# Attention results computed transposed on two column halves, with small rings for mixed values and results

### Which function is being tuned?

```python
mix_v  = top-2 of (x @ Ws) per token and head, sigmoid weights, over 8 experts
v      = einsum('bthe,bted->bhtd', mix_v, einsum('btc,edc->bted', x, Wv))
scores = einsum('bhid,bhjd->bhij', q * DH ** -0.5, k)     # 16 heads, DH = 64
probs  = softmax(scores)
attn   = einsum('bhij,bhjd->bihd', probs, v)
res    = einsum('bthe,bthd,efd->bthf', mask_o, attn, Wo)  # mask_o: top-2 of 8
x      = x + gb * res.sum(axis=2)
```

### What was edited?

The two operands of probabilities times values change places: the values of a head (128x64) are loaded as weights and the transposed probabilities (128x256) stream past, which gives the result transposed, 64 channels by 256 tokens. The even head of a pair goes to partitions 0 to 63 of O, the odd one to 64 to 127. A pair is done in every second slot. ScalarE copies the result of four heads to `oT`; a new step, `face`, turns it back with four 128x128 transposes into X, and ScalarE copies that to `attn`, now a ring of two parts of four heads. `PTs` has four buffers instead of two. `V2` becomes a ring of four parts of 512 columns instead of eight such parts, with a semaphore for each. Some steps of the plan move by half a slot to two slots.

```diff
-        V2 = sb("V2", [P, 2, 32, DH])
+        V2 = sb("V2", [P, 4, 512])
-        PTs = sb("PTs", [P, 2, 2, L])
+        PTs = sb("PTs", [P, 4, 2, L])
+        oT = sb("oT", [P, 2, L])
-        attn = sb("attn", [P, 2, H, DH])
+        attn = sb("attn", [P, 2, 2, 4 * DH])
...
-        plan(1.0, ("A2b", "store", 1, 3), scalar=2.5)
-        plan(2.5, ("A2b", "read", 1))
+        plan(1.0, ("A2b", "face", 1, 3), scalar=1.5)
+        plan(2.0, ("A2b", "store", 1, 3))
+        plan(3.5, ("A2b", "read", 1))
+        for part in range(3):
+            plan(5.0 + 4 * part, ("A2a", "face", 0, part), scalar=5.5 + 4 * part)
+        plan(17.0, ("A2a", "face", 0, 3), scalar=17.5)
+        plan(22.5, ("A2a", "face", 1, 0))
+        plan(25.0, ("A2a", "face", 1, 1), scalar=25.5)
+        plan(29.0, ("A2a", "face", 1, 2))
...
         for part in range(4):
-            plan(5.5 + 4 * part, ("A2a", "store", 0, part))
-        for part in range(3):
-            plan(21.5 + 4 * part, ("A2a", "store", 1, part))
+            plan(6.0 + 4 * part, ("A2a", "store", 0, part))
+        plan(23.5, ("A2a", "store", 1, 0))
+        plan(26.0, ("A2a", "store", 1, 1))
+        plan(29.5, ("A2a", "store", 1, 2))
...
+                elif name == "face":
+                    s, part = a
+                    fill(b, s_oa, lag, 4 * s + part + 1)
+                    pe.wait_ge(s_ot.sem, s_ot.at(k, 4 * s + part + 1))
+                    for it in range(2):
+                        for n in range(2):
+                            last = nc.tensor.transpose(X[:, it * L + n * P:it * L + (n + 1) * P], oT[:, n, it * P:(it + 1) * P], ident)
+                    last.then_inc(s_of.sem, 1)
...
-            def attend(k, i):
-                s, h = divmod(i, H)
-                if h == 0:
+            def attend(k, n):
+                s, pair = divmod(n, H // 2)
+                if pair == 0:
                     pe.wait_ge(s_v[s].sem, s_v[s].at(k, 64))
-                if i % 4 == 0:
-                    pe.wait_ge(s_oa.sem, s_oa.at(k, i // 4))
-                pe.wait_ge(s_pt.sem, s_pt.at(k, i + 1))
-                for it in range(2):
-                    for jt in range(2):
-                        o = ((h % 4) * 2 + it) * DH
-                        last = nc.tensor.matmul(O[:, o:o + DH], PTs[:, i % 2, jt, it * P:(it + 1) * P],
-                                                v[:, s, jt * H + h, :], start=(jt == 0), stop=(jt == 1))
-                last.then_inc(s_pv.sem, 1)
+                if n % 2 == 0:
+                    pe.wait_ge(s_ot.sem, s_ot.at(k, n // 2))
+                pe.wait_ge(s_pt.sem, s_pt.at(k, 2 * n + 2))
+                for jt in range(2):
+                    for e in range(2):
+                        last = nc.tensor.matmul(O[e * DH:(e + 1) * DH, n % 2 * L:(n % 2 + 1) * L], v[:, s, jt * H + 2 * pair + e, :],
+                                                PTs[:, (2 * n + e) % 4, jt, :], start=(jt == 0), stop=(jt == 1))
+                last.then_inc(s_pv.sem, 2)
...
-                        if i:
-                            attend(k, i - 1)
+                        if i % 2 == 0 and i:
+                            attend(k, i // 2 - 1)
...
                 elif name == "mix":
                     rc, s = a
                     act.wait_ge(s_vm.sem, s_vm.at(k, 2 * rc + s + 1))
+                    f = 2 * rc + s
                     act.wait_ge(s_pw.sem, s_pw.at(k, 64))
-                    nc.scalar.activation(V2[:, s, 8 * rc:8 * rc + 8, :], X[:, :].rearrange("p (r d) -> p r d", r=8), ACT.Copy)\
-                        .then_inc(s_v2.sem, 1)
+                    act.wait_ge(s_vw[f % 4].sem, s_vw[f % 4].at(k, 16 * (f // 4)))
+                    nc.scalar.activation(V2[:, f % 4, :], X[:, :], ACT.Copy).then_inc(s_v2.sem, 1)
...
+                elif name == "face":
+                    s, part = a
+                    act.wait_ge(s_of.sem, s_of.at(k, 4 * s + part + 1))
+                    act.wait_ge(s_aw[part % 2].sem, s_aw[part % 2].at(k, 32 * s + 16 * (part // 2)))
+                    nc.scalar.activation(attn[:, part % 2, :, :].rearrange("p b e -> p (b e)"), X[:, :], ACT.Copy).then_inc(s_oa.sem, 1)
...
             def copy_probs(k, i):
                 act.wait_ge(s_tp.sem, s_tp.at(k, i + 1))
-                act.wait_ge(s_pv.sem, s_pv.at(k, i - 1))
-                nc.scalar.activation(PTs[:, i % 2, :, :].rearrange("p j i -> p (j i)"), PT[:, :], ACT.Copy).then_inc(s_pt.sem, 1)
+                act.wait_ge(s_pv.sem, s_pv.at(k, i - 2 - i % 2))
+                nc.scalar.activation(PTs[:, i % 4, :, :].rearrange("p j i -> p (j i)"), PT[:, :], ACT.Copy).then_inc(s_pt.sem, 1)
 
             def copy_attn(k, n):
-                s, part = divmod(n, 4)
                 act.wait_ge(s_pv.sem, s_pv.at(k, 4 * n + 4))
-                if part == 0:
-
-                    act.wait_ge(s_aw.sem, s_aw.at(k, 64 * s))
-                nc.scalar.activation(attn[:, :, 4 * part:4 * part + 4, :],
-                                     O[:, :].rearrange("p (h b d) -> p b h d", h=4, b=2), ACT.Copy).then_inc(s_oa.sem, 1)
+                act.wait_ge(s_of.sem, s_of.at(k, n))
+                nc.scalar.activation(oT[:, :, :].rearrange("p n i -> p (n i)"), O[:, :], ACT.Copy).then_inc(s_ot.sem, 1)
```

More of the change, by code:

```diff
@@ L145, in build @@
         mixT = sb("mixT", [P, 32, H])
-        V2 = sb("V2", [P, 2, 32, DH])
-        psb = V2[:, 0, :, :].rearrange("p r d -> p (r d)")
+        V2 = sb("V2", [P, 4, 512])
         P2 = sb("P2", [P, 32, DH])
@@ L168, in build @@
         ob = sb("ob", [P, 2, DM])
-        wq_stage = V2[0:DH, :, :, :].rearrange("p s r d -> p (s r d)")[:, 0:H * DM].rearrange("p (h c) -> p h c", h=H)
-        wk_stage = V2[0:DH, :, :, :].rearrange("p s r d -> p (s r d)")[:, H * DM:2 * H * DM].rearrange("p (h c) -> p h c", h=H)
+        wq_stage = V2[0:DH, :, :].rearrange("p r d -> p (r d)").rearrange("p (h c) -> p h c", h=H)
+        wk_stage = A2b[0:DH, :, :].rearrange("p r d -> p (r d)").rearrange("p (h c) -> p h c", h=H)
         vst = v[:, :, :, :].rearrange("p s r d -> p (s r d)")
@@ L219, in build @@
         s_v = [sig("v0", 64), sig("v1", 64)]
-        s_pw, s_vw, s_aw = sig("pw", 64), sig("vw", 128), sig("aw", 128)
+        s_pw = sig("pw", 64)
+        s_vw = [sig(f"vw{j}", 32) for j in range(4)]
+        s_aw = [sig("aw0", 64), sig("aw1", 64)]
         s_hT2, s_cht, s_chc = sig("hT2"), sig("cht"), sig("chc")
@@ L224, in build @@
                                                                sig("pv", SLOTS), sig("oa", 8))
+        s_ot, s_of = sig("ot", 8), sig("of", 8)
         s_xr, s_gb, s_rl, s_mo, s_moT, s_A2, s_bdo, s_z, s_zs, s_res, s_o1, s_ob, s_out = (
@@ L398, in step @@
                     sp.wait_ge(s_ps.sem, s_ps.at(k, t + 1))
-                    sp.dma_start(p_dram[k, :, t * 512:(t + 1) * 512], psb[:, t * 512:(t + 1) * 512]).then_inc(s_pw.sem, 16)
+                    sp.dma_start(p_dram[k, :, t * 512:(t + 1) * 512], V2[:, t, :]).then_inc(s_pw.sem, 16)
                 elif name == "put":
                     rc, s = a
-                    sp.wait_ge(s_v2.sem, s_v2.at(k, 2 * rc + s + 1))
-                    sp.dma_start(v_dram[k, s, :, 8 * rc:8 * rc + 8, :], V2[:, s, 8 * rc:8 * rc + 8, :]).then_inc(s_vw.sem, 16)
+                    f = 2 * rc + s
+                    sp.wait_ge(s_v2.sem, s_v2.at(k, f + 1))
+                    sp.dma_start(v_dram[k, s, :, 8 * rc:8 * rc + 8, :].rearrange("p r d -> p (r d)"), V2[:, f % 4, :])\
+                        .then_inc(s_vw[f % 4].sem, 16)
                 elif name == "store":
@@ L407, in step @@
                     sp.wait_ge(s_oa.sem, s_oa.at(k, 4 * s + part + 1))
-                    sp.dma_start(a_dram[k, s, :, :, heads], attn[:, :, :, :].rearrange("p b h d -> p b (h d)")[:, :, heads])\
-                        .then_inc(s_aw.sem, 16)
+                    sp.dma_start(a_dram[k, s, :, :, heads], attn[:, part % 2, :, :]).then_inc(s_aw[part % 2].sem, 16)
                 elif name == "out":
@@ L640, in body @@
                 if heads:
-                    attend(k, SLOTS - 1)
+                    attend(k, SLOTS // 2 - 1)
                 s, lag, j = freed[0]
@@ L756, in step @@
                         if is_pair(k - 1):
-                            act.wait_ge(s_vw.sem, s_vw.at(k - 1, 128))
-                    nc.scalar.activation(psb[:, t * 512:(t + 1) * 512], X[:, :], ACT.Copy).then_inc(s_ps.sem, 1)
+                            for ring in s_vw:
+                                act.wait_ge(ring.sem, ring.at(k - 1, 32))
+                    nc.scalar.activation(V2[:, t, :], X[:, :], ACT.Copy).then_inc(s_ps.sem, 1)
                 elif name == "mix":
@@ L785, in step @@
                     s = a[0]
-                    act.wait_ge(s_vw.sem, s_vw.at(k, 128))
+                    for ring in s_vw:
+                        act.wait_ge(ring.sem, ring.at(k, 32))
                     if is_pair(k - 1):
@@ L793, in step @@
                     s = a[0]
```

(3 more changed lines are left out.)

### Where does the old version spend its time?

The page is one execution under the profiler, slowest core; times in us unless marked ns, Lnnn a source line. Parts: engine busy times, 40 slices in busy tenths (PEclk is TensorE's granted clock), DMA queues, the critical chain, the costliest instruction groups (busy, mean ns, idle before and its releaser), DMA issues. The chain is left out here.

```text
span 1781.6 us, 25105 instructions
## 1 busy us (share of the span) xinstructions
PE 1459.3 (82%) x8187; PEld 1120.9 (63%) x8187; DVE 1228.8 (69%) x1496; ACT 812.7 (46%) x1998; POOL 211.1 (12%) x68
## 2 busy tenths in 40 slices
PE   3366566888989889889988899888988999988995
PEld 2112243657666667767666776667675777788885
DVE  0399888798869776876869775975878775523230
ACT  1322413544555445544555454544564454435551
POOL 0000030013010320113010210113011201030000
PEclk9867767888999999888999999997999999999996
DMA  3031334444452561634362552544363545334222
GB/s 63 20 135 58 112 88 118 91 109 123 95 107 78 127 148 36 138 86 129 85 122 88 141 113 54 132 110 104 78 126 97 130 95 88 69 82 74 44 47 46
DMA packets 242735, 168.71 MB, mean 95 GB/s; under 512 B 175280, under 2 KB 212384, under 8 KB 242592
## 3 DMA queue, kind: packets, MB, share of 16 engines
q1 hardware_dynamic: 76192, 124.97, 23.0%
q10 hardware_dynamic: 166400, 41.95, 17.6%
HBM read 120.21 MB, written 46.68 MB: 94 GB/s over the span
## 5 line engine op out<-in xcount | busy, mean ns | idle before, releaser
L1095 DVE TENSOR_REDUCE nmax<-S 128x2 f32<-128x512 f32 x256 | 175.6, 686 | 299.7 <-PE S L587 299.6
L512 PE MATMUL Y<-bx,cst 128*128 128x512 f32 x512 | 287.4, 690 | 47.5 <-DVE bx L992 47.5
L610 PEld LDWEIGHTS O<-v,PTs 128*128 128x128 f32 x2048 | 279.1, 198 | 64.5 <-issue 53.6
L587 PE MATMUL S<-hT,qs 128*128 128x256 f32 x1024 | 294.2, 414 | 25.1 <-DVE qs L1090 24.0
L985 DVE TENSOR_TENSOR_SCAN bx<-dA,bx 128x1024 f32<-128x1024 f32 x128 | 296.6, 2318 | 13.2
L808 ACT ACTIVATE Pm<-S,nmax 128x256 f32<-128x256 f32 x512 | 236.6, 470 | 106.8 <-DVE nmax L1095 90.0
L610 PE MATMUL O<-v,PTs 128*128 128x64 f32 x2048 | 265.3, 274 | 0.0
L725 ACT ACTIVATE dA<-dt,a_neg 128x510 f32<-128x510 f32 x256 | 169.9, 716 | 152.8 <-DVE bx L985 99.2
L587 PEld LDWEIGHTS S<-hT,qs 128*128 128x128 f32 x1024 | 191.8, 208 | 50.0 <-DVE qs L1090 29.4
L512 PEld LDWEIGHTS Y<-bx,cst 128*128 128x128 f32 x512 | 111.7, 224 | 177.2 <-issue 124.0
L596 PE MATMUL PT<-cst,Pm 128*128 128x128 f32 x1024 | 171.0, 293 | 62.1 <-ACT PTs L815 59.3
(11 more groups left out here) (121 smaller groups left out, 1425.7 us busy)
## 6 DMA issues: line engine op xcount, KB each, us to landing
Bb<-bc_rows SPq DMA_DIRECT2D x64, 512.0 KB, 4.5
Cb<-bc_rows SPq DMA_DIRECT2D x64, 512.0 KB, 5.6
mixed_rows<-V SPq DMA_DIRECT2D x64, 256.0 KB, 2.2
v<-mixed_rows ACTq DMA_DIRECT2D x64, 256.0 KB, 6.4
attn_rows<-attn SPq DMA_DIRECT2D x64, 256.0 KB, 2.5
A2b<-attn_rows ACTq DMA_DIRECT2D x64, 256.0 KB, 6.5
proj_rows<-V SPq DMA_DIRECT2D x32, 256.0 KB, 2.1
P<-proj_rows ACTq DMA_DIRECT2D x32, 256.0 KB, 6.4
```

What stands on the lines that cost most here:

```text
L512: last = nc.tensor.matmul(Y[m][:, :], ident, bx[:, c % 3, j, :], start=(c < 2 and j == 0), stop=(c >= NCH - 2 and j == 1))
L587: last = nc.tensor.matmul(S[i % 2][:, it * L:(it + 1) * L], qs[:, i // 2 % 2, i % 2, it * P:(it + 1) * P], hT2[:, s * L:(s + 1) * L], star ...
L610: last = nc.tensor.matmul(O[:, o:o + DH], PTs[:, i % 2, jt, it * P:(it + 1) * P], v[:, s, jt * H + h, :], start=(jt == 0), stop=(jt == 1))
L1095: nc.vector.tensor_reduce(nmax[:, i % 2, :], S[i % 2][:, :].rearrange("p (i j) -> p i j", i=2), AX.X, ALU.max, negate=True).then_inc(s_mx. ...
```

### How long did it take before?

| what | value |
|---|---|
| time, median of 3 runs | 1776.49 us (1770.61 to 1781.92) |
| the profiled execution's own time | 1783.36 us |
| its span in the profile | 1781.6 us |
| mean granted TensorE clock | 0.896 |
| TensorE busy, multiplications | 1459.3 us, 82% |
| TensorE busy, weight loads | 1120.9 us, 63% |
| VectorE busy | 1228.8 us, 69% |
| ScalarE busy | 812.7 us, 46% |
| probabilities times values (L610): multiplications | 265.3 us in 2048 records, mean 274 ns |
| the same: weight loads | 279.1 us, mean 198 ns |
| copy of four heads' result on ScalarE (L823) | 38.1 us in 64 instructions, mean 596 ns |

### Faster or slower?

Run time went up by 0.72%.

| what | before | after |
|---|---|---|
| time, median of the runs | 1781.66 us (20 runs) | 1794.38 us (20 runs) |
| ratio | | 1.0072, 95% interval 1.0049 to 1.0096 |
| the profiled execution's own time | 1783.36 us | 1800.12 us |
| its span | 1781.6 us | 1798.3 us |
| mean granted clock | 0.896 | 0.906 |

A forecast was written before the change was run, and what follows sets the result against it. The prediction took TensorE's time, counted from group start to group start, as the bound. The product's 58 us less and the turn back's 38 more gave about 20 us less, 1756 us, range 1715 to 1832.

The forecast's parts named there:

- TensorE sets the pace: Middle of the run: TensorE, busy 175.97 of 200 us, was taken as the limit, so its time priced the change.
- the term of 58 us less for the product: Probabilities times values: a pair of heads takes 1.23 us instead of 1.68, 0.45 less, over 128 pairs.
- Turning the transposed result back: 64 turns of four transposes at 0.44 us, 28 us more, plus an estimated 10 us of waits for bank X.
- Do the halves overlap: Pair's product: only partial overlap of column halves, five steps of 0.215 us instead of eight, 1.08 us; full overlap about 1730 us.
- changing the form: Entering the 64-column form for the product and returning from it: 0.15 us per pair.
- The slower side: Column halves not overlapping in 4-byte passes: a pair costs 1.87 us, kernel about 1838; chance of slower overall 0.31.
- The rings: Rings of four replacing larger buffers, with stores issued long before reuse: no time counted.

### Why was the prediction wrong?

The forecast was 1756 us, 20 us less than the kernel before. Measured were 1794.4 us, 0.7% more than before: inside the stated range of 1715 to 1832 us, but on the other side of the kernel before.

**Main cause.** The pair's product was put in the slots where TensorE leads and taken from those where it waits. The step of the prediction that failed is its first: "TensorE sets the pace" through the middle of the run, "so I price the change by TensorE's time". From it came the term of 58 us less for the product (0.45 us for each of 128 pairs). With the turn back left out, which isolates that term, the kernel took 1774.6 us against 1781.7: 0.4%, about 7 us less instead of 58.

A share of 88% busy was read as if every slot were TensorE's. The slots, one for each head, alternate: the even ones also hold the projection Q, the odd ones do not. Where no other step of TensorE's falls in them, TensorE leads only in the even slots. The odd ones are held at 2.41 us by a chain: odd head's scores (1.03 us), their row maximum on VectorE (0.69), copy of Q on VectorE (0.68), next even head's scores. The change took the product out of the odd slots, where its 0.84 us cost nothing (the slot takes 2.41 us with it and without it), and put both heads' into the even ones, which grew by 0.32 us. So a plain pair of slots lost 0.32 us where the forecast had a gain of 0.45. Where both slots held another step of TensorE's, the trace of the last pass does show a gain, 0.52 us a pair.

Three comparisons show that place is the cause. With the same work, but the product in the odd slots, the changed kernel took 1767.7 us, 0.9918 of the kernel before instead of 1.0072. The old product with both heads in the even slots, otherwise the kernel before with small rings, took 1821.0 us against 1781.8 with the rings alone. And with the turn back left out, the product in the even slots gained 0.4%, in the odd slots 2.3% (1738.9 us), about 41 us of the 58. Place costs the changed kernel 1.5%, about 27 us; without that loss it would have been the faster one, even with the turn back. Why the last 17 us of the 58 did not come either was not tested.

**Second cause, forecast.** Turning the transposed result back was put at 38 us (28 for transposes, 10 for waits). Left out, the changed kernel took 1774.6 us, 1.1% or about 20 us less; with the product in the odd slots it cost about 27 us, which the noise of that run does not tell from 20. The cost is real and the term was too large. The transposes do take 0.44 us each time, start to start; how much of the 20 us is their time and how much waits stays open.

**Do the halves overlap.** The result of one head goes to one half of the array's columns, that of the other to the other half. It was said that only every second pass would overlap, five steps for eight passes, 1.08 us and 0.15 us for changing the form, 1.23 us a pair. They overlap fully: eight passes of 256 columns take 1.01 us from start to start, where four full-width ones take 0.86, and the trace has their starts in twos, mostly 6 or 7 ns apart. The Trainium skill, "TensorEngine Tiling (Array Packing)", section "Tiling Modes", says that different tiles can load weights and multiply in parallel; the trace agrees. The same section says that changing the tiling mode drains the engine. The trace fits that, though it shows no drain as such: the step from the scores to the product takes 0.96 us instead of 0.87, and the one after Q takes 0.97 instead of 0.92, 0.14 in all, about the 0.15 that was put for it. In all a pair costs 1.16 us (0.84 and the 0.32 by which the even slot grew), less than forecast. By TensorE's time the change was therefore better than the sum: 128 times 0.52, 67 us, less 28. What was wrong was to count TensorE's time as the kernel's.

**The slower side.** The way named for it was halves that do not overlap, at 1838 us, which the stated range did not even reach. That did not happen; the kernel got slower with full overlap, which no rival covered.

**The middle passes.** In the four passes from the third to the sixth the change moved the profiled execution by 0.5 us. There, 12 to 14 of the 32 intervals from row maximum to row maximum in each pass are alike to 0.01 us in both kernels (in the sixth pass 5.63, 8.55 and 8.02 us in three slots), which says that something other than the product sets them. VectorE, 77% busy from 900 to 1100 us, is the likely one, but no run isolated it. The passes are not wholly fixed: with the product in the odd slots and without the turn back they took 16.7 us less.

**The rings** were counted as nothing. For the rings of mixed values and of transposed probabilities that was right: with them alone the kernel took 1781.8 us, ratio 1.0000 (0.9968 to 1.0032). The ring of results, `attn`, came only together with the transposed product and was not tested by itself.

### What carries over to other kernels?

A busy share of 88% is an average of slots with different limits. Before pricing a change by the busiest engine's time, take the start-to-start time of each kind of slot in a plain stretch and look for the slots in which that engine waits, even for a moment. Here TensorE waited 0.27 us in the odd slot: taking 0.84 us of work from there gained nothing, and what was added to the even slot cost all of its 0.32 us. If a change joins the work of two slots in one, try it in the slot that waits; here that choice was worth 1.5%, twice the whole measured difference.

### What did the runs show of the hardware?

- Two 64-column products on the two halves of the array, in fp32, ran side by side: eight passes of 256 columns in 1.01 us, against 0.86 us for four full-width passes, with starts in twos mostly 6 or 7 ns apart.
- Around them, the step from the 128-column scores to the 64-column product took 0.96 us instead of 0.87, and the step after the next 128-column group 0.97 instead of 0.92: about 0.14 us for changing the form and back.
- In one slot ScalarE stood 3.0 us for a store to land and 3.5 us to issue four reads. With two such reads planned later, one of them just ahead of a copy that TensorE waited for, the kernel was 1.9% slower than the changed kernel by the ratios, and the interval at that place grew from 5.84 us to between 11.3 and 12.6.
